# Projections and output products of an attention stage as pairs of 64-row TensorE tiles, in whole pieces

**Trace summary.** The page is one execution under the profiler, slowest core; times in us unless marked ns, Lnnn a source line. Parts: engine busy times, 40 slices in busy tenths (PEclk is TensorE's granted clock), DMA queues, the critical chain, the costliest instruction groups (busy, mean ns, idle before and its releaser), DMA issues. The chain is left out here.

```text
span 4023.9 us, 80271 instructions
## 1 busy us (share of the span) xinstructions
PE 3781.5 (94%) x25370; PEld 1667.2 (41%) x25498; DVE 3086.8 (77%) x8405; ACT 2495.5 (62%) x2984; POOL 540.8 (13%) x1395
## 2 busy tenths in 40 slices
PE   2899999999999999999999769999999999999998
PEld 1222222222222222223222146666666666666665
DVE  8677777777777777777774378888888888888887
ACT  0799888888898898889899723333333333333332
POOL 3222222122212221221221000000000000000000
PEclk7899999999999999999999979999999999999999
DMA  3222122222222222222221020000000000000000
GB/s 72 64 59 69 44 70 69 55 59 69 70 48 69 69 65 48 65 69 69 48 66 43 32 47 22 21 21 21 21 21 21 21 21 21 21 16 21 21 21 16
DMA packets 432463, 177.95 MB, mean 44 GB/s; under 512 B 347216, under 2 KB 431840, under 8 KB 432096
## 3 DMA queue, kind: packets, MB, share of 16 engines
q1 hardware_dynamic: 425008, 170.72, 16.6%
q10 hardware_dynamic: 7088, 3.02, 0.3%
HBM read 56.25 MB, written 33.55 MB: 22 GB/s over the span
## 5 line engine op out<-in xcount | busy, mean ns | idle before, releaser
L398 ACT ACTIVATE prob<-psS 128x1024 f32<-128x1024 f32 x2048 | 1950.2, 1028 | 328.2 <-PE psS L697 320.1
L709 PE MATMUL psO<-prob,v_stat 128*32 128x512 f32 x8192 | 1103.1, 611 | 0.7 <-ACT prob L398 0.4
L1017 ACT ACTIVATE sig<-psG,unscale 128x512 f32<-128x512 f32 x384 | 263.8, 687 | 1098.1 <-PE psG L1301 1098.1
L697 PE MATMUL psS<-qk 64*128 64x512 f16 x4096 | 748.3, 389 | 51.5 <-DMA qk<-parts 24.9
L697 PEld LDWEIGHTS psS<-qk 64*128 64x128 f16 x4096 | 195.1, 93 | 1145.1 <-ACT prob L398 864.1
L1301 PE MATMUL psG<-xT,w_f 128*128 128x512 f16 x2304 | 561.1, 380 | 18.0 <-DVE w_f L1068 17.9
L1321 PE MATMUL psD<-w_f,hid 128*128 128x256 f16 x4608 | 565.6, 273 | 7.0 <-DVE hid L1079 0.3
L1301 PE MATMUL psU<-xT,w_f 128*128 128x512 f16 x2304 | 561.2, 380 | 0.0
L1321 PEld LDWEIGHTS psD<-w_f,hid 128*128 128x128 f16 x4608 | 450.7, 98 | 128.7 <-DVE hid L1079 0.6
L1168 DVE SCALAR_TENSOR_TENSOR sig<-psG,unscale,sig 128x512 f32<-128x512 f32 x384 | 286.8, 747 | 206.8 <-ACT sig L1017 201.7
L662 PE MATMUL pr<-wqkv,xT 128*128 128x256 f16 x2160 | 302.4, 277 | 46.1 <-DVE y L558 30.4
(11 more groups left out here) (179 smaller groups left out, 3282.3 us busy)
## 6 DMA issues: line engine op xcount, KB each, us to landing
x_tile<-in_L_attn_x SPq DMA_DIRECT2D x64, 256.0 KB, 2.8
y<-in_L_attn_x SPq DMA_DIRECT2D x16, 1024.0 KB, 5.3
x<-y SPq DMA_DIRECT2D x16, 1024.0 KB, 4.4
xb<-x SPq DMA_DIRECT2D x32, 512.0 KB, 3.8
out<-yb SPq DMA_DIRECT2D x32, 512.0 KB, 2.9
qk<-parts SPq DMA_TRANSPOSE x128, 3.7
xT<-x_parts SPq DMA_TRANSPOSE x64, 2.7
w_f<-in_L_ffn_gate_w SPq DMA_DIRECT2D x2, 512.0 KB, 14.7
```

Source lines behind the costliest of these rows:

```text
L398: nc.scalar.activation(prob[:, n % 8, :], psS[:, n % 2, :], ACT.Exp, scale=DH ** -0.5 / (QS * QS)).then_inc(exp_done, 1)
L697: mm = pe.matmul(psS[:, n % 2, 512 * e:512 * e + 512], qk[r, par, 1, pair, P * s:P * s + P], qk[r, par, 0, pair, 512 * h:512 * h + 512], s ...
L709: mm = pe.matmul(psO[32 * j:32 * j + 32, h, :], vstat[:, s, j].rearrange("p a d -> p (a d)"), prob[:, (4 * s + 2 * h + j // 2) % 8, 512 * ...
L1017: nc.scalar.activation(sig[:, c % 2, :], psG[:, c % 2, :], ACT.Sigmoid, scale=unscale[:, 0:1]).then_inc(sig_done, 1)
```

**Old kernel.**

- profiled execution: time, span: 4025.83 us, 4023.9 us
- busy: TensorE, VectorE, ScalarE, GpSimd: 94%, 77%, 62%, 13%
- mean granted TensorE clock: 0.977
- exponentials, line 398: 2048, 1950.2 us busy; idle before them 328.2 us, 320.1 of it until scores
- projections, line 662, 128x256 f16: 2160, 302.4 us busy; idle before them 46.1 us, 30.4 of it until the additions to y

**Task.**

```python
def quat_linear(x, W, b):          # W: 4 x 64 x 64
    A = jnp.einsum('btcd,wdo->btcwo', x.reshape(B, T, 4, D4), W) + b
    r = A[:, :, 0, 0] - A[:, :, 1, 1] - A[:, :, 2, 2] - A[:, :, 3, 3]
    ...                            # i, j, k likewise
    return jnp.concatenate([r, i, j, k], axis=-1)
q = quat_norm(quat_linear(x, qW, qb)); k = quat_norm(quat_linear(x, kW, kb)); v = quat_linear(x, vW, vb)
scores = jnp.einsum('bthd,bshd->bhts', q_, k_) * scale + jnp.mean(jnp.sin(J[:T])) * 0.1
out = jnp.einsum('bhts,bshd->bthd', softmax(scores), v_).reshape(B, T, D)
x = layernorm(x + quat_linear(out, oW, ob))
```

**Modification.** x^T is stored on both halves of the partitions, in four chunks of 64 columns of x, and the weights of one chunk lie as q (lower half) and k (upper half), or v on both. A q/k piece is now 12 pairs of matmuls of 64 rows: the lower tile computes q, the upper k of one token tile, into the two banks of `pr`. The v piece is 12 pairs, one token tile for each half. An output product is two halves, each one pair of 64-row tiles. Of the eight rounds, three carry a whole piece of 12 pairs, four half an output product and one nothing; there are 24 matmuls in a piece where there were 6. VectorE's order is interleaved: q/k of the first tile, an addition to y, scales, then the second tile; v last. GpSimd writes the parts of x twice, and ScalarE helps to lay out the weights at the start.

```diff
-        pr0 = ctx.enter_context(nc.psum_tensor("pr0", [P, 512], F32))
-        pr1 = ctx.enter_context(nc.psum_tensor("pr1", [P, 512], F32))
+        pr = ctx.enter_context(nc.psum_tensor("pr", [P, 2, 512], F32))
...
-        OGROUPS = [(0, 0), (1, 2), (0, 4), (1, 6)]
+        OGROUPS = [0, 2, 4, 6]
-        PIECES = ("q a", "k a", "q b", "k b", "out 0", "out 1", "v a", "v b")
+        PIECES = {1: "qk a", 3: "out 0", 5: "out 0", 7: "qk b", 9: "out 1", 11: "out 1", 13: "v"}
+        PART = {3: 0, 5: 1, 9: 0, 11: 1}
...
-                G.tensor_tensor(x16[:, :, 0], xt[:], by, ALU.mult).then_inc(PL_X.sem, 1)
+                for tile in range(2):
+                    of_tile = xinv[:, k, tile:tile + 1].unsqueeze(2).unsqueeze(3).to_broadcast([P, 4, 2, COMP])
+                    G.tensor_tensor(x16[:, 0, tile], xt[:, tile].rearrange("p (c r) -> p c r", r=COMP).unsqueeze(2).to_broadcast([P, 4, 2, COMP]),
+                                    of_tile, ALU.mult).then_inc(PL_X.sem, 1)
...
-                G.tensor_tensor(x16[:, :, 1], xt[:], x16[:, :, 0], ALU.subtract).then_inc(PL_X.sem, 1)
+                G.tensor_tensor(lo, twice, hi, ALU.subtract).then_inc(PL_X.sem, 1)
...
                 if norm_group:
                     turn, divide = norm(g - 1, hg % 2 == 0)
                     turn(0)
+                    divide(0)
                     turn(1)
-                    divide(0)
-                scale_next()
-                if norm_group:
-                    divide(1)
+                for k, u in enumerate((ua, ub)):
+                    if prep:
+                        take_qk(u, k, hg % 2)
+                        squares(u)
+                        inverse_norms(u)
+                        normalise(u, k, 16 * (g + 4))
+                    if two:
+                        if hg == 2 and k == 0:
+                            dve.wait_ge(y_biased, b * ST + ST)
+                        add_proj(n, po, two[k])
+                    if prep:
+                        low_parts(u, k)
+                    if k == 0:
+                        scale_next()
+                        if norm_group:
+                            divide(1)
...
                 if prep:
+                    for k in range(2):
+                        take_v(g + 4, k, hg % 2, nxt, hg * 2 + k, staged)
...
+            def project(slot, tiles, buf, banks, done, part=None):
+
+                for c in range(4) if part is None else (2 * part, 2 * part + 1):
                     for xp, wp in ((0, 0), (1, 0), (0, 1)):
-                        mm = pe.matmul(out_, xT[:, buf, k, xp, a, :], wqkv[:, wp, a, m, :], start=(a == 0 and xp == wp),
-                                       stop=(a == 1 and wp == 1), skip_group_check=True)
...
+                        for e in range(2):
+                            r = slice(64 * e, 64 * e + 64)
+                            mm = pe.matmul(banks[:, e, 0:D], xT[r, buf, xp, tiles[e], c, :], wqkv[r, wp, c, slot, :],
+                                           start=(c == 0 and xp == wp), stop=(c == 3 and wp == 1), tile_position=(64 * e, 0),
+                                           skip_group_check=True)
+                if part != 0:
+                    mm.then_inc(done, 1)
+
+            def out_proj(n, hp, i, part):
+
+                t0 = OGROUPS[i]
+                DV_OT.wait(pe, n, "n0" if t0 < 4 else "n1")
+                if part:
+                    pe.wait_ge(proj_half, n * NOG + i + 1)
+                for e in range(2):
+                    t, r = e ^ part, slice(64 * e, 64 * e + 64)
+                    mm = pe.matmul(pr[:, t, 0:D], ot[r, P * (t0 + t):P * (t0 + t) + P], wo[r, hp, :], start=(part == 0),
+                                   stop=(part == 1), tile_position=(64 * e, 0), skip_group_check=True)
+                mm.then_inc(proj_done if part else proj_half, 1)
```

More of the change, by code:

```diff
@@ L114, in attention @@
         xt = sb("x_tile", [P, 2, D])
-        x16 = sb("x_parts", [P, 2, 2, D], F16)
-        xT = sb("xT", [P, 2, 2, 2, 2, P], F16)
+        x16 = sb("x_parts", [P, 2, 2, 4, 2, COMP], F16)
+        xT = sb("xT", [P, 2, 2, 2, 4, P], F16)
         xpow, xinv, xun, xunv = (sb(n, [P, 2, 2]) for n in ("x_pow", "x_inv", "x_un", "x_unv"))
@@ L126, in attention @@
         parts = sb("parts", [P, 2, 2, HEADS, 4, DH], F16)
-        wqkv = sb("wqkv", [P, 2, 2, 3, D], F16)
+        wqkv = sb("wqkv", [P, 2, 4, 2, D], F16)
         wo = sb("wo", [P, 2, D])
@@ L148, in attention @@
         wtmp = base[:, 2560:3072].rearrange("p (m o) -> p m o", m=2)
-        wfull = prob[:, 3:5, :].rearrange("p a b -> p (a b)")[:, 0:1536].rearrange("p (a m o) -> p a m o", a=2, m=3)
+        wfull = prob[:, 3:5, :].rearrange("p a b -> p (a b)").rearrange("p (c m o) -> p c m o", c=4, m=2)
         psS = ctx.enter_context(nc.psum_tensor("psS", [P, 2, T], F32))
         psO = ctx.enter_context(nc.psum_tensor("psO", [P, 2, 512], F32))
-        pr0 = ctx.enter_context(nc.psum_tensor("pr0", [P, 512], F32))
-        pr1 = ctx.enter_context(nc.psum_tensor("pr1", [P, 512], F32))
+        pr = ctx.enter_context(nc.psum_tensor("pr", [P, 2, 512], F32))
         j_loaded = sem("j_loaded")
@@ L170, in attention @@
         v_staged = sem("v_staged")
+        proj_half = sem("proj_half")
         proj_done = sem("proj_done")
@@ L174, in attention @@
         DV_S = Steps(sem("dve_scale"), ["max", "clamp", "pow", "inv", "un", "unv"])
-        PL_X = Steps(sem("pool_x"), ["hi", "xs", "lo"])
+        PL_X = Steps(sem("pool_x"), ["hi0", "hi1", "xs", "lo"])
         x_turned = sem("x_turned")
@@ L178, in attention @@
         sp_passed = sem("sp_passed")
-        PE_QK = Steps(sem("pe_qk"), ["q", "k"])
+        PE_QK = Steps(sem("pe_qk"), ["qk"])
         PE_V = Steps(sem("pe_v"), ["v"])
@@ L185, in attention @@
                       + [f"out{s}" for s in range(ST)])
-        DV_NORM = Steps(sem("dve_norm"), ["o0", "o1", "r0", "m0", "r1", "m1"])
+        DV_NORM = Steps(sem("dve_norm"), ["o0", "r0", "m0", "o1", "r1", "m1"])
         DV_OT = Steps(sem("dve_ot"), ["n0", "n1"])
@@ L242, in turn_x @@
                 if not (isinstance(w, int) and w < 2):
-                    PE_V.wait(sp, 2 * (w - 2) + 1, "v")
+                    PE_V.wait(sp, w - 2, "v")
                     sp.sem_inc(sp_passed, 1)
-                sp.dma_start_transpose(xT[:, k].rearrange("p k t a b -> p (k t a) b"),
-                                       x16[:].rearrange("p k t d -> p (k t d)")).then_inc(x_turned, 16)
+                sp.dma_start_transpose(xT[:, k].rearrange("p t k c b -> p (t k c) b"),
+                                       x16[:].rearrange("p t k c e r -> p (t k c e r)")).then_inc(x_turned, 16)
             def turn_qk(u, k, par, s):
@@ L310, in split_x @@
                 G, by = nc.gpsimd, xinv[:, k].unsqueeze(2).to_broadcast([P, 2, D])
+                twice = xt[:].rearrange("p k (c r) -> p (k c) r", r=COMP).unsqueeze(2).to_broadcast([P, 8, 2, COMP])
+                hi, lo = (x16[:, t].rearrange("p k c e r -> p (k c) e r") for t in range(2))
                 DV_S.wait(pool, w, "inv")
@@ L313, in split_x @@
                     pool.wait_ge(x_turned, 16 * w)
-                G.tensor_tensor(x16[:, :, 0], xt[:], by, ALU.mult).then_inc(PL_X.sem, 1)
-                PL_X.wait(pool, w, "hi")
+                for tile in range(2):
+                    of_tile = xinv[:, k, tile:tile + 1].unsqueeze(2).unsqueeze(3).to_broadcast([P, 4, 2, COMP])
+                    G.tensor_tensor(x16[:, 0, tile], xt[:, tile].rearrange("p (c r) -> p c r", r=COMP).unsqueeze(2).to_broadcast([P, 4, 2, COMP]),
+                                    of_tile, ALU.mult).then_inc(PL_X.sem, 1)
+                PL_X.wait(pool, w, "hi1")
                 G.tensor_tensor(xt[:], xt[:], by, ALU.mult).then_inc(PL_X.sem, 1)
                 PL_X.wait(pool, w, "xs")
-                G.tensor_tensor(x16[:, :, 1], xt[:], x16[:, :, 0], ALU.subtract).then_inc(PL_X.sem, 1)
+                G.tensor_tensor(lo, twice, hi, ALU.subtract).then_inc(PL_X.sem, 1)
             split_x(0, 0)
@@ L389, in _ @@
             nc.scalar.activation(jt[:, 1:2], jt[:, 0:1], ACT.Exp, scale=0.1 / D).then_inc(act_setup, 1)
+            act.wait_ge(w_loaded, 16 * NW)
+            for i in range(4):
+                for o in range(4):
+                    nc.scalar.activation(wfull[64:P, i, :, o * COMP:o * COMP + COMP], wbase[64:P, 1:3, o ^ i, :], ACT.Copy,
+                                         scale=SIGN.get((i, o), 1.0)).then_inc(act_setup, 1)
             def body(g, hg, b, par, edge):
@@ L444, in _ @@
             for i in range(4):
-                rows = slice(64 * (i % 2), 64 * (i % 2) + 64)
                 for o in range(4):
@@ L448, in _ @@
                     cols = slice(o * COMP, o * COMP + COMP)
-                    V.tensor_scalar(wfull[rows, i // 2, :, cols], wbase[rows, :, o ^ i, :], sgn, None, ALU.mult).then_inc(dve_setup, 1)
```

(117 more changed lines are left out.)

**Effect.** The edit saved 0.74% of the run time.

The changed kernel takes 3997.87 us (median; 3996.08 to 3999.21) against 4026.91 us for the kernel before: a ratio of 0.9926, 95% interval 0.9913 to 0.9939. It is 29 us faster; 72 us were forecast.

A forecast was written before the change was run, and what follows sets the result against it. TensorE and ScalarE were taken to bound the attention stage together. A gain of 0.9 to 1.7 us in 60 groups (55 to 100 us), less some 5 us of prologue, led to 3955 us, range 3905 to 4015.

The forecast's parts named there:

- A group of 34.0 us, eight rounds of 4.00 us and 2 us of waits that the change ends: Attention stage before the change: eight filled rounds take 32.0 us; the other 2 us are waits for VectorE to empty a bank.
- A group of 33.1 us after the change if nothing is saved at the change of tile shape: Attention group after the change: three rounds of 4.75 us, five of 3.77 us; about 32.3 us with savings around pieces.
- The prologue: Before the attention rounds: the doubled split of x on GpSimd was to cost some 5 us.
- The rival: TensorE projections: paired tiles run one after another, piece 3.05 us, group 37.7 us, kernel about 4250 us; slower by over 0.2%: 0.14.

**Why the prediction was right in direction and too large.**

**The main cause.** The gain of 29 us is one wait that went, and not by the tiles. In the first of a batch's four groups GpSimd added the output bias to y, the sum that the output products are added to, in 6.3 us, just as VectorE worked on the second token tile; VectorE's operations lasted two to three times as long (0.29 us became 0.71), the addition to y that empties the bank came late, and the v piece on TensorE waited up to 3.0 us, 30.4 us in 14 batches. Behind the wait the granted clock fell: it was 0.95 on average in the first group of the ninth batch, and is 1.00 in that of the changed kernel. In the changed kernel the scales of x are computed later, the load of y stands behind them in the DMA queue, and the additions fall where VectorE is idle: the first group went from 36.24 to 33.55 us, 37.7 us in 14 batches, and the other three groups together changed by 0.14 us a batch. A later start (7.7 us) and smaller differences at both ends of the stage made 26.5 us of it by the traces. With y loaded early in the changed kernel the wait was back and the kernel took 4067.81 us; with the bias added to one column of 256 in both kernels the old one took 3983.84 us and the changed one 3991.95 us.

**The Trainium skill on this.** Its page "SBUF — State Buffer", section "Who interferes with whom", says that a VectorE instruction with two SBUF inputs contends with a GpSimd instruction that reads SBUF, and calls what they contend for an exclusive lock. The trace agrees: in the changed kernel a VectorE addition of 128x256 with two inputs, 0.43 us by itself, lasted 2.24 us beside GpSimd's longest operation, 2.46 us, and both ended within 0.3 us of each other.

**A group of 34.0 us, eight rounds of 4.00 us and 2 us of waits that the change ends, in each of 60 groups.** This step of the prediction failed. 34.0 us was the mean of a stretch that held two stalled first groups and a stop at the end of the loop; it was then applied to 60 groups. Undisturbed groups (without the long wait and the stop) took 32.8 to 33.7 us already, 33.3 us on average, and the change brought them to 33.15 us. Little of that was waiting. The one round that was read carries a projection; a round with an output product takes 4.29 us, and eight rounds without a wait add up to 32.76 us in the kernel before (starts of rounds):

```profile
1200.43 0.39 PE L697 MATMUL psS<-qk 64*128 64x512 f16 x2
...
1228.90 0.39 PE L697 MATMUL psS<-qk 64*128 64x512 f16 x2
...
1233.19 0.39 PE L697 MATMUL psS<-qk 64*128 64x512 f16 x2
```

The long wait sat in one group of four: 2.69 / 4 = 0.67 us a group, where 0.9 to 1.7 us were forecast. The stop at the loop's end, 14 us in five places from 260 to 2150 us, stayed.

**A group of 33.1 us after the change if nothing is saved at the change of tile shape, 32.3 us if 0.1 us is saved on either side of a piece.** An undisturbed group measured 33.15 us, but it met the first figure by luck: two errors cancel. No row read ahead of the change shows the 0.1 us. The saving did come: the score step ahead of a piece fell from 0.32 to 0.23 us, a pair costs 0.109 us where 0.127 us was put in, and a round with a whole piece takes 4.43 us and not 4.75 us. But the round behind it takes 4.07 us where 3.77 us was assumed, and the remaining ones 3.82 us. ScalarE has two halves of the score bank and no other store of work. While TensorE does 1.31 us of projection ScalarE runs dry, and again during the next product with v, 0.41 and 0.37 us:

```profile
1200.41 2.85 ACT L409 ACTIVATE prob<-psS 128x1024 f32<-128x1024 f32 x3
1203.68 1.02 ACT L409 ACTIVATE prob<-psS 128x1024 f32<-128x1024 f32 x1 [0.41 <-PE psS L704]
1205.08 9.58 ACT L409 ACTIVATE prob<-psS 128x1024 f32<-128x1024 f32 x10 [0.37 <-PE psS L704]
```

What the short rounds have to spare does not make up for it: with whole pieces in three rounds a group without output products took 1.77 to 1.97 us longer than with the same pieces spread over six.

**Tiles against whole pieces.** In groups with projections and no output products: 31.61 us before, 30.78 us with 64-row tiles and spread pieces, 33.38 us with 128-row matmuls and whole pieces, 32.75 us as changed. In the last batch, which has output products alone: 31.23 us before and 30.06 us as changed. So projections lost 1.14 us a group, and the output products, halved and in 64-row tiles, won 1.17 us; that fits undisturbed groups that stayed nearly where they were. With 128-row matmuls in the new schedule the whole kernel took 4035.23 us: the tiles are needed to pay for the whole pieces.

**The Trainium skill on tiles.** Its page "TensorEngine Tiling (Array Packing)", section "Tiling Modes", says that a change of tiling mode drains TensorE and that tiles work independently. The trace agrees: 0.32 us ahead of a piece with a change of mode and 0.23 us without, and 24 matmuls of 64 rows in 1.31 us.

**The prologue.** It was to lose 5 us to the doubled split of x; it lost 7.7 us. The first exponential comes at 124.3 us instead of 116.6 us, and at 116.5 us with the old layout of x and the weights. GpSimd's split of x takes 5.7 us for 3.3 us, and the transpose of x lands after 3.7 us for 2.7 us.

**The rival.** That the two tiles of a pair run one after another, for a kernel of some 4250 us, is refuted: a pair takes 0.109 us, one 128-row matmul had been put at 0.127 us.

**What to carry to other kernels.**

Before a mean per group is multiplied by the number of groups, take the groups apart: here one in four held the whole wait, and its price was spread over all. An engine that is 13% busy can still set the pace through the operations of another that it slows, and a change of a DMA's place in its queue can move such a collision out of the way, or into it; look at where GpSimd's long operations lie against VectorE's critical chain. Where two engines hand each other work through two buffers, look at even pieces before cheaper ones: here whole pieces in three rounds cost 1.77 to 1.97 us a group, and the cheaper matmuls saved 0.63 to 0.83 us.

**What the runs showed that was not expected.**

Eight additions of 128x256 on GpSimd, 6.3 us a batch and 100 us in the run, cost the kernel before 46 us: it took 4030.14 us with them and 3983.84 us with 255 of the 256 columns left out. Moving them alone was no remedy: later in the old kernel they held up the staging of v, and the kernel took 4040.54 us.

A wait of TensorE cost more than its length here. With y loaded early in the changed kernel TensorE waited 3.21 us; the 24 matmuls behind the wait took 2.74 us for 1.47 us, at a granted clock of 0.50, the lower of its two levels (1.2 GHz for 2.4). The row gives a stretch, its length, the busy times of TensorE, its weight loads, VectorE, ScalarE and GpSimd, then the clock, the DMA share and GB/s:

```profile
1265.40:1268.60 3.20, 3.14 (x30) 1.83 (x32) 1.33 (x6) 0.00 (x0) 0.00 (x0) 0.50 0.32 74
```

The mean granted clock of that group was 0.91, for 1.00 in the next, and the first groups lost 5.3 us on average (38.82 against 33.55 us).

Behind the last exponential the changed kernel took 2.8 us longer by the traces, and that is the change as well. The last four output products, which took TensorE one stretch of 3.88 us before, now take both banks each, and three of them wait for the addition of the one before (1.02, 0.78 and 0.78 us). The last of them ends 11.6 us behind the last exponential instead of 7.3 us; the feed-forward stage behind it gave some 1.2 us back, and no run looked into that.
